# Early-fusion layer on one core: two pieces of VectorE work placed in later units of a software pipeline

## What was changed

The scalings of the second norm's first part are issued at the head of unit 6 and no longer at the head of unit 5. The division of head group 0 is issued at the head of unit 11 and no longer at the head of unit 9. The second part of the norm stays in unit 7. No operation is added, removed or changed in size.

```diff
             NORM1 = (AT["conv", 3] + 1, AT["conv", NC - 1] + 1)
-            NORM2 = (AT["proj", 1] + 1, AT["proj", 3] + 2)
+            NORM2 = (AT["proj", 1] + 2, AT["proj", 3] + 2)
             WEIGHTS, GELU = AT["xtT", 0], AT["hidden", 0] + 1
-            DIVIDE = {2: NG - 1, 9: 0, 19: 1}
+            DIVIDE = {2: NG - 1, 11: 0, 19: 1}
```

## The computation

```python
def _layernorm(x, axis=-1, eps=1e-05):
    return (x - mean(x)) / jnp.sqrt(var(x) + eps)

# attention, 12 heads of 16
qkv = x @ qkv_w.T + qkv_b
attn = softmax(einsum('bhnd,bhmd->bhnm', q, k) * hd ** -0.5)
out = einsum('bhnm,bhmd->bhnd', attn, v) @ proj_w.T + proj_b

# soft mixture of 8 experts with 4 slots each
Xn = X * (1.0 / (norm(X) + EPS))
logits = einsum('bmd,dnp->bmnp', Xn, sp)
D, C = softmax over tokens, softmax over slots
X_tilde = einsum('bmd,bmnp->bnpd', Xn, D)
H = gelu(einsum('bnpd,ndh->bnph', X_tilde, W_down) + b_down)
Y = einsum('bnpd,bmnp->bmd', einsum('bnph,nhd->bnpd', H, W_up) + b_up, C)

h = concatenate([tokens(x), txt], axis=1)
h = h + attention(_layernorm(h))
h = h + experts(_layernorm(h))
```

## The kernel as it stood

| | before |
|---|---|
| median of 3 runs | 3418.71 us |
| profiled execution: own time, span | 3429.05 us, 3427.2 us |
| TensorE matmul busy | 3230.8 us (94%) |
| VectorE busy | 1816.9 us (53%) |
| ScalarE busy | 2381.2 us (69%) |
| GpSimd busy | 234.0 us (7%) |
| mean granted TensorE clock | 0.953 of full speed |
| the first group's division, one sampled image | 0.99, 1.00 and 1.00 us (L848, L851, L856) |
| TensorE in 600 to 1600 us of the span | 977.13 us busy, granted clock 0.97 |

### Its profile

One profiled execution on the slowest core, in us unless ns is written; L12 is line 12 of the kernel. 1 busy time (PEld: TensorE's weight loads), 2 busy tenths in 40 slices (PEclk: granted clock), 3 DMA queues, 4 the chain that ended last, 5 costly groups with the idle time before them and its releaser, 6 DMA issues.

```text
span 3427.2 us, 60675 instructions
## 1 busy us (share of the span) xinstructions
PE 3230.8 (94%) x24072; PEld 1758.7 (51%) x24072; DVE 1816.9 (53%) x5515; ACT 2381.2 (69%) x3105; POOL 234.0 (7%) x325
## 2 busy tenths in 40 slices
PE   3899999999999999999999999999999999999984
PEld 2455555555555555555555555555555555555532
DVE  3245555555555555555555555555555555555644
ACT  0577777777777777777777777777777777777761
POOL 0000000000000000000000000000000000000000
PEclk6799999999999999999999999999999999999996
DMA  1433432332432332432332443332443343334310
GB/s 57 87 86 68 95 81 68 80 85 66 95 85 66 79 85 66 95 88 68 74 85 67 95 89 71 70 86 70 92 90 79 71 86 86 73 88 94 68 30 16
DMA packets 114818, 263.98 MB, mean 77 GB/s; under 512 B 23639, under 2 KB 52723, under 8 KB 114525
## 3 DMA queue, kind: packets, MB, share of 16 engines
q1 hardware_dynamic: 114524, 260.00, 33.7%
HBM read 160.60 MB, written 99.26 MB: 76 GB/s over the span
## 4 chain that ended last, share of the span: by engine, by line
PE 85%; DVE 9%; POOL 2%; issue 1%; ACT 1%; DMA 0%; SPq 0%; POOLq 0%; ACTq 0%; DVEq 0%
PE ps_o L518 27%; PE ps_s L502 20%; PE ps_a L414 9%; PE ps_a L421 5%; PE ps_a L397 4%; PE ps_a L392 4%; PE ps_c L433 4%; PE ps_c L486 3%; PE ps_a L395 2%; PE ps_a L393 2%; POOL pow L1057 2%; DVE x L803 1%; PE ps_c L441 1%; DVE den L851 1%; DVE h L882 1%
## 5 line engine op out<-in xcount | busy, mean ns | idle before, releaser
L602 ACT ACTIVATE probs<-ps_s 122x808 f32<-122x808 f32 (+2 forms) x2688 | 2117.4, 840 | 817.0 <-PE ps_s L502 810.7
L518 PE MATMUL ps_o<-probs,v 122*17 122x404 f32 (+2 forms) x10752 | 1072.5, 518 | 0.4 <-ACT probs L602 0.4
L502 PE MATMUL ps_s<-Qs,Ks 48*122 48x404 f32 (+2 forms) x5376 | 867.8, 399 | 10.4 <-ACT probs L602 10.0
L502 PEld LDWEIGHTS ps_s<-Qs,Ks 48*122 48x122 f32 (+2 forms) x5376 | 393.7, 178 | 642.1 <-ACT probs L602 461.1
L518 PEld LDWEIGHTS ps_o<-probs,v 122*17 122x17 f32 (+2 forms) x10752 | 250.4, 98 | 494.2 <-issue 493.5
L414 PE MATMUL ps_a<-xnT,w_qk_sb 96*128 96x404 f32 x768 | 317.1, 536 | 6.7 <-DVE parts L726 5.5
L714 DVE TENSOR_TENSOR h<-ps_a,pos_sb 122x192 f32<-122x192 f32 x192 | 68.4, 356 | 373.7 <-PE ps_a L397 365.6
L726 DVE SCALAR_TENSOR_TENSOR parts<-ps_a,b_qk_sb,parts 128x404 fp32r<-128x404 f32 x192 | 122.1, 636 | 261.8 <-ACT parts L619 261.8
L433 PE MATMUL ps_c<-w_p_sb,oT 128*122 128x192 f32 x896 | 181.7, 343 | 58.7 <-DVE h L882 51.5
L619 ACT ACTIVATE parts<-ps_a,b_qk_sb 128x404 fp32r<-128x404 f32 x192 | 114.7, 598 | 154.2 <-PE ps_a L414 154.2
L392 PE MATMUL ps_a<-w_conv_sb,xa_sb 128*122 128x192 f32 (+1 forms) x768 | 170.1, 345 | 44.0 <-DVE h L714 34.2
(11 more groups left out here) (136 smaller groups left out, 3052.1 us busy)
## 6 DMA issues: line engine op xcount, KB each, us to landing
scr_parts<-parts SPq DMA_DIRECT2D x96, 808.0 KB, 3.4
Qs<-scr_parts SPq DMA_DIRECT2D x576, 101.0 KB, 3.7
Ks<-scr_parts SPq DMA_DIRECT2D x576, 101.0 KB, 5.0
xa_sb<-in_x SPq DMA_DIRECT2D x32, 756.0 KB, 4.6
out<-y SPq DMA_DIRECT2D x32, 457.5 KB
xb_sb<-in_x SPq DMA_DIRECT2D x64, 189.0 KB, 5.2
out<-y SPq DMA_DIRECT2D x32, 89.2 KB
h<-in_txt SPq DMA_DIRECT2D x32, 57.8 KB
```

Source lines behind the costliest of these rows:

```text
L502: last = mm(ps_s[0:m, hf, r, 0:HF], Ks[64 * r:64 * r + kr, buf, pair, first(tile):first(tile) + m], Qs[64 * r:64 * r + kr, buf, pair, hf * ...
L518: last = mm(ps_o[32 * j:32 * j + HD + 1, hf, 0:HF], v[0:m, b % 2, tile, 4 * g + j], probs[0:m, (b + unit) % 2, j, hf * HF:hf * HF + HF], s ...
L602: nc.scalar.activation(probs[0:m, (b + unit) % 2, 2 * pair:2 * pair + 2, hf * HF:hf * HF + HF], ps_s[0:m, hf, :, 0:HF], ACT.Exp).then_inc( ...
```

## Timing with the edit

Change in run time: -3.8%.

| | before | after |
|---|---|---|
| median | 3418.17 us (6 runs, 3415.88 to 3445.61) | 3292.45 us (6 runs, 3287.62 to 3299.25) |
| ratio, 95% interval | | 0.9621 [0.9589, 0.9654] |
| profiled execution: own time, span | 3429.05, 3427.2 us | 3299.25, 3297.4 us |
| TensorE busy, mean granted clock | 3230.8 us, 0.953 | 3165.2 us, 0.971 |
| TensorE busy in 600 to 1600 us, granted clock | 977.13 us, 0.97 | 997.03 us, 1.00 |

What follows compares the result with a forecast made beforehand. TensorE was taken to bound the kernel; per image 1.5 + 3.1 + 0.6 - 0.5 = 4.7 us, times 32 images about 150 us, takes 3418.7 to about 3268 us, range 3235 to 3350.

Steps and rivals of the forecast that it cites:

- Which engine bounds, and that the stops go: TensorE bounds; its stops behind VectorE's order in units 5 and 9 go, saving 1.5 and 0.6 us an image.
- The rest ahead of xnT 3: Unit 9: about 0.25 of the 0.84 us wait stays, since one short transpose stands between xnT 2 and xnT 3.
- That the low clock goes with the stop: Behind the stop ahead of proj 3: the low granted clock goes with the stop, saving 3.1 us an image.
- The prediction's fear: Small waits that are left still bring the clock down: 99 us come back, ending near 3367 us; no chance given.
- The price of the low clock over the run: Low clock behind the first stop: 3.1 us lost per image, taken for 32 images, 99 us.
- The new waits: Unit 6: scalings push the collection back some 2 us, costing 0.5 us an image of waiting for the sums' broadcast.
- The sum: Per image 1.5 + 3.1 + 0.6 - 0.5 = 4.7 us, times 32 about 150 us, to about 3268 us.
- The division's 3 us: Unit 11: the moved division fits in VectorE's idle time, with little to spare before v 2.
- The way to a slower kernel: Scalings hold back x2T 0 and collection; TensorE stops 2 us or more in units 6, 7; near 3460 us; slower 0.03.

## Looking back

### Why the prediction was right, and which of its terms were off

**The main cause, shown.** VectorE takes its work in order. Before the change, the scalings of the second norm stood ahead of the drain of proj 2, a piece of the projection whose PSUM bank the next piece, proj 3, needs, and VectorE first waited about 2.1 us for GpSimd's powers, then scaled. TensorE needed that drain for proj 3 and stopped for 1.46 us in each image; behind 23 of the 30 mid-run stops its granted clock then fell to half, at 3.41 us lost each (in the one execution traced). With the scalings one unit later alone the kernel took 3313.5 us against 3419.4: 106 us, most of the measured 126; its trace has neither that stop nor a low stretch in mid-run. With them left in the same unit but issued behind that drain it took 3306.4 us, so the order against one drain is the cause, not the unit. The Trainium skill, TensorE: Matmul & The Clock Gate, Architectural detail: the array is 16× 32×32, not 1× 128×128, calls the queues of ScalarE and VectorE strict FIFO; the traces here agree, with a drain ready at about 1669.8 us and taken at 1671.6, behind the scalings.

**Which engine bounds, and that the stops go: right.** The prediction said TensorE bounds the kernel and that both of its stops were VectorE's order. Waits fell by 48.9 us ahead of proj 3 (forecast 1.5 us an image, 48 us) and by 16.8 us ahead of xnT 3 (forecast 0.6 us an image, 19 us). The rest ahead of xnT 3, a transpose in a later unit whose bank's drain stood behind the division, is 0.30 us an image and was forecast as 0.25.

**That the low clock goes with the stop: right.** The granted clock of the steady part rose from 0.97 to 1.00, and the stops of 0.3 us that remain do not bring it down. The prediction's fear that they might (3367 us) did not come true.

**The price of the low clock over the run: the step that missed.** The prediction took the 3.1 us of one image for all 32: 99 us. The trace of before has low stretches behind 23 of the 30 mid-run stops, 78 us, and in the last 200 us of the run, where the pipeline drains, the kernel after loses 12 us more than the kernel before. By the page, (1 - 0.953) x 3427.2 = 161 us were lost to the clock before and (1 - 0.971) x 3297.4 = 96 us after: 65 us net, not 99. The step that failed is the count, which was read off one image; the size of one was nearly right (3.1 us forecast, 3.2 us of an image's length measured).

**The new waits: mis-sized.** The collection, pushed back by the scalings, was to cost 0.5 us an image, 16 us. It costs 0.19 us (sixteen matmuls of unit 7 take 1.74 us and not 1.55, as a weight load among them waits for the broadcast of the softmax sums), 6 us. With the scalings behind the drain, in the earlier unit, that cost is gone.

**The sum.** Forecast 48 + 99 + 19 - 16 = 150 us, 3268 us; measured 48.9 + 65 + 16.8 - 6 = 125 us from the traces. The traced executions lie 129.8 us apart, so some 5 us have no term of their own; that the medians, 126 us apart (3292.45 us), meet the 125 more closely is chance. The range held the time. The division's 3 us did fit where they went, in unit 11: the v matmuls behind them wait 2.7 us in all, as before.

**The way to a slower kernel** needed the first transposes of the second norm (x2T 0) to stop for the scalings in each image. The prediction said that the scalings would end about when TensorE gets there, and they do: their end at 1698.71 us releases the weight load at 1698.82 and the matmul at 1698.85, with no idle time. Nothing was to spare; twice, in the last 140 us of the run, it did stop, 4.6 us in all.

**The two moves do not add.** With the division moved alone the kernel took 3355.7 us, 64 us less, of which the waits explain 17. The stops ahead of proj 3 were all still there (51.8 us), but in its trace, 82 us shorter than that of before, only 3 of 30 were followed by the low clock. Apart the moves bring 106 and 64 us, together 126: each takes away the same low stretches.

**What stays open.** What decides behind which stop the clock falls. It is not the stop's length (1.46 us in both kinds) nor its place in the image. With the pipeline delayed once by 2 us the next four stops passed without the low clock, then the low stretches returned, 21 in all; the time did not change (3417.2 against 3419.4 us), and one trace cannot show that the delay did it. Nor is it shown whether the division's move acted through the shorter image or through the shorter stop ahead of xnT 3. The Trainium skill, TensorE: Matmul & The Clock Gate, What's actually happening, says that the window of the activity monitor behind the gate runs freely and is not reset when a kernel starts. That fits stops of one length with two outcomes. That the kernel before scatters from 3408 to 3456 us through a differing number of low stretches is likely but argued: its four runs over 3446 us have a mean granted clock of 0.946 to 0.951, the other nine 0.955 to 0.958, and none of these thirteen was traced.

### What to carry to other kernels

When TensorE waits for a drain, look at what stands ahead of that drain in the draining engine's order, above all work that itself waits for a third engine: putting it behind the drain costs nothing and here was as good as moving it a unit on. Price a stop by its own length plus what the clock loses behind it, but count how often that happens over the whole run, not in one image. And measure such moves apart as well as together: a small move elsewhere can bring nearly four times its waits, here because the clock fell behind fewer of the stops that it left as they were.

### What the runs showed of the hardware

- A TensorE stop of 1.46 us was enough for the granted clock to fall from 2.4 to 1.2 GHz for about 7 us, 3.41 us lost, but the same stop also passed without it: behind 7 of 30 in the kernel before, 27 of 30 with the division moved alone.
- Stops of 0.3 us (after the change) and 0.84 us (in unit 9, before it and with the scalings moved alone) were not followed by a low stretch in mid-run.
- In the kernel before, the stops are 102.4 us apart while the low clock follows each, and 99.2 us apart afterwards: the low stretch costs 3.2 us of the image's length, nearly all that the granted clock says was lost. After the change an image takes 97.2 us.
